# Gate rows spread by transfers, twelve identity products at the start, and table loads ahead of waits

## The edit

The eight products against `PickAll`, VectorE's four copies of their banks and the waits on them go. In their place SyncE writes the finished gate rows to DRAM and reads them back, broadcast to all partitions, before it issues the loads of W1 and W2. ScalarE's `setup` (copies of the modulation out of the banks) moves from ahead of the first normalisation to behind it. TensorE runs twelve 128x128 products of the identity ahead of the modulation's products. Each table load moves ahead of the waits of its function.

```diff
+            sp.wait_ge(s["rows_fin"], 1)
+            sp.dma_start(gate_dram.rearrange("o (b n) -> (o b) n", b=B), Wmod[0:B, 0:2 * D]).then_inc(s["gate_row"], 16)
+            sp.wait_ge(s["gate_row"], 16)
+            sp.dma_start(Gate[:].rearrange("p b j d -> p (b j d)"), gate_dram.to_broadcast([P, B * 2 * D])).then_inc(s["gate"], 16)
             sp.dma_start(W1[:, :, 1, :].bitcast(F32), w1T).then_inc(s["w1_in"], 16)
...
             def root(b, k, mv, lnv, out):
+                table(LOG)
...
                 wait(act, mv, C * b + C)
-                table(LOG)
...
                 root(b, 0, "mv1", "lnv1", "rstd1")
-                if b == 0:
-                    setup()
...
                 ins.then_inc(s["xhat1"], 1)
+                if b == 0:
+                    setup()
...
             def sex(b, u):
+                table(LOG)
                 wait(act, "sh", b + 1)
                 wait(act, "w01", b)
-                table(LOG)
...
+                    table(GELU)
                     wait(act, "h_ps", j * HB + (n + 1))
-                    table(GELU)
...
             def scan(b, u):
-                if b == 0:
-                    spread()
...
-                wait(dve, "gate", 4)
+                wait(dve, "gate", 16)
...
+            def warm(n):
+                for i in range(n):
+                    mm(bWarm[:, 0:P], Id, Id, start=True, stop=True)
+            pe.wait_ge(s["ident"], 1)
+            warm(WARM[0])
             pe.wait_ge(s["wmod_in"], 16)
...
             def gl(b, u):
...
                 mm(bGl[:], Wgl[:], HT[:], start=True, stop=True).then_inc(s["gl_ps"], 1)
-                if b == 0:
-                    gate_rows()
```

More of the change, by code:

```diff
@@ L50 @@
 CLOSED = [(TOP * T * (B - 2 + k) + E * (BT - 1)) // BT for k in range(CLASSES - 1)]
+WARM = (12, 0)
 RW = D + 2
@@ L58, in build_program @@
     y_dram = nc.dram_tensor("expert_out", (TOP * N, D), F32, kind="Internal").ap()
+    gate_dram = nc.dram_tensor("gate_rows", (1, B * 2 * D), F32, kind="Internal").ap()
     with ExitStack() as ctx:
@@ L81, in build_program @@
         PadAt = sb("PadAt", [P, E], I32)
-        Gate = sb("Gate", [P, 2, B, D])
+        Gate = sb("Gate", [P, B, 2, D])
         XR = [sb(f"XR{r}", [P, BH, RW]) for r in range(RING)]
@@ L178, in build_program @@
         YS += [QB[:].rearrange("p h t -> p (h t)").rearrange("p (r h d) -> p r h d", h=BH, d=D)[:, r] for r in range(EB - TURN)]
-        PickAll = O[0:B].rearrange("b c v -> b (c v)").rearrange("b (k p) -> b k p", k=B)
         a_ctx.close()
@@ L195, in build_program @@
         bSetup, bRows, bWgl = psT, psS0, pjB
-        bGate = [psS0, pjB, psS1, psD]
+        bWarm = psD
         CNT = C * E
@@ L222, in build_program @@
         names = ("c_in wmod_in gl_in proj_in attn_in w1_in w2_in xin0 xin1 xin2 ident_a ident const hmask count0 "
-                 "silu_act silu_dve cols_ps cols rows_all_ps rows_all rows_ab rows_mul rows_fin pick_all gate_ps gate "
+                 "silu_act silu_dve cols_ps cols rows_all_ps rows_all rows_ab rows_mul rows_fin gate_row gate "
                  "wgl_ps wgl neg_b wo_fin bn1 mv1 lnv1 rstd1 nmr xhat1 xT1 hT gl_ps relu gl_sb ex1 ln1 cum dif fd "
@@ L529, in n1 @@
                 ins.then_inc(s["xhat1"], 1)
+                if b == 0:
+                    setup()
             def ht(b, u):
+                if b == 0:
+                    act.wait_ge(s["cols"], 4)
                 wait(act, "xT1", b + 1)
@@ L596, in sg @@
             def sg(b, u, c):
+                table(SILU)
                 wait(act, "vg_ps", C * b + c + 1)
                 wait(act, "o_sb", 2 * (b - 2) + c // 2 + 1)
-                table(SILU)
                 nc.scalar.activation(Sg[u][:, c, :], bV[c][:, DV:], ACT.Silu).then_inc(s["sg"], 1)
@@ L611, in sq @@
                 if b == 0:
-                    act.wait_ge(s["gate_ps"], 4)
+                    act.wait_ge(s["gate_row"], 16)
                 nc.scalar.activation(Sq[:, 2 * half:2 * half + 2, :], bO[half][:].rearrange("p (c v) -> p c v", c=2),
@@ L720, in setup @@
                 v.tensor_scalar(NegGb[:], Gb[:], -1.0, None, ALU.mult).then_inc(s["neg_b"], 1)
-                dve.wait_ge(s["ident"], 1)
-                v.tensor_copy(PickAll, IdRw[0:B, 0:B].rearrange("b (k o) -> b k o", o=1).to_broadcast([B, B, P])).then_inc(s["pick_all"], 1)
                 dve.wait_ge(s["rows_all"], 1)
@@ L734, in setup @@
                 dve.wait_ge(s["count0"], 1)
[L736 to L741, removed]
             def low(n):
@@ L899, in wob @@
                 wait(dve, "wo_fin", 1)
-                wait(dve, "gate", 4)
+                wait(dve, "gate", 16)
                 wait(dve, "at_ps", b)
-                v.tensor_tensor(WoB[:], Wo[:], Gate[:, 0, b, :].rearrange("p (o d) -> p o d", o=1).to_broadcast([P, 2, D]),
+                v.tensor_tensor(WoB[:], Wo[:], Gate[:, b, 0, :].rearrange("p (o d) -> p o d", o=1).to_broadcast([P, 2, D]),
                                 ALU.mult).then_inc(s["wo_b"], 1)
@@ L1096, in combine @@
                 dve.wait_ge(s["ysum"], b + 1)
-                gb = Gate[:, 1, b, :].rearrange("p (o d) -> p o d", o=1).to_broadcast([P, C, D])
+                gb = Gate[:, b, 1, :].rearrange("p (o d) -> p o d", o=1).to_broadcast([P, C, D])
                 v.tensor_tensor(Y[:, b, 0, :, :], Y[:, b, 0, :, :], gb, ALU.mult).then_inc(s["ygb"], 1)
@@ L1125, in _ @@
             mm(bWgl[:, 0:DK], W1kT[:], W2k[:], start=True, stop=True).then_inc(s["wgl_ps"], 1)
[L1126 to L1138, removed]
+            warm(WARM[1])
             def T1(b, u):
@@ L1148, in gl @@
                 wait(pe, "pt", C * b - 3)
+                if b == 0:
+                    pe.wait_ge(s["cols"], 4)
+                    pe.wait_ge(s["rows_all"], 1)
+                    pe.wait_ge(s["wgl"], 1)
                 wait(pe, "hT", b + 1)
                 mm(bGl[:], Wgl[:], HT[:], start=True, stop=True).then_inc(s["gl_ps"], 1)
-                if b == 0:
-                    gate_rows()
             def q(b, u):
@@ L1176, in vp @@
                     wait(pe, "o_sb", 2 * b - 1)
-                    wait(pe, "gate", 3 if b == 0 else 0)
                 elif c == 2:
                     wait(pe, "pt", C * b - 2)
-                    wait(pe, "gate", 4 if b == 0 else 0)
                 else:
```

## The computation

```python
mod = (_silu(L0_c) @ L0_wmod).reshape(L0_c.shape[0], 6, 1, -1)
sa, ca, ga, sb, cb, gb = (mod[:, 0], mod[:, 1], mod[:, 2], mod[:, 3], mod[:, 4], mod[:, 5])
ga = (2 * (ga >= 0) - 1) * jnp.maximum(jnp.abs(ga), 0.25)
gb = (2 * (gb >= 0) - 1) * jnp.maximum(jnp.abs(gb), 0.25)
h = _layernorm(x, axis=-1) * (1 + ca) + sa
x = x + ga * _L0_attn_ref(h, ...)
h = _layernorm(x, axis=-1) * (1 + cb) + sb
x = x + gb * _L0_ffn_ref(h, ...)
```

## The kernel as it stood

| | |
|---|---|
| time, median of 3 runs | 383.25 us (382.97 to 385.56) |
| profiled execution | 381.84 us, span 379.1 us |
| busy: TensorE, VectorE, ScalarE, GpSimd | 327.6, 253.7, 246.6, 172.8 us |
| ScalarE's table loads | 22, 28.2 us in all, 10.7 us of idle time before them |
| table loads in the chain that ended last, from 208 to 252 us | 11.7% |
| W1 and W2 loads, issue to landing | 8.5 and 12.8 us |

### Profiler output for the unedited kernel

The page is one execution under the profiler, slowest core; times in us unless marked ns, Lnnn a source line. Parts: engine busy times, 40 slices in busy tenths (PEclk is TensorE's granted clock), DMA queues, the critical chain, the costliest instruction groups (busy, mean ns, idle before and its releaser), DMA issues.

```text
span 379.1 us, 8457 instructions
## 1 busy us (share of the span) xinstructions
PE 327.6 (86%) x2302; PEld 282.6 (75%) x2303; DVE 253.7 (67%) x821; ACT 246.6 (65%) x563; POOL 172.8 (46%) x212
## 2 busy tenths in 40 slices
PE   3798899898998989989796497889999999999930
PEld 2447678595785948859486497889999999999930
DVE  4366999999999979779875845376343334444962
ACT  3639598788987889787672276575655565556610
POOL 5000000450714417054170273457888887776770
PEclk9999999999999999999998789999999999999985
DMA  6880000010100101001012031123543322226734
GB/s 179 271 327 3 0 0 3 15 43 1 45 16 21 39 0 42 17 22 37 1 51 63 12 103 44 43 62 92 166 113 94 92 76 85 79 66 217 255 109 138
DMA packets 27414, 28.85 MB, mean 76 GB/s; under 512 B 4285, under 2 KB 22112, under 8 KB 27248
## 3 DMA queue, kind: packets, MB, share of 16 engines
q1 hardware_dynamic: 22832, 19.92, 17.7%
q0 software_dynamic: 4544, 8.47, 6.8%
HBM read 16.62 MB, written 12.67 MB: 77 GB/s over the span
## 4 chain that ended last, share of the span: by engine, by line
PE 58%; DVE 20%; issue 9%; ACT 5%; POOL 3%; DMA 3%; DVEq 1%; POOLq 0%; SPq 0%; ACTq 0%
PE ps L1346 15%; PE ps L1213 5%; PE ps L1332 5%; PE ps L1334 4%; PE ps L1333 4%; PE ps L1272 4%; POOL expert_out L465 3%; PE ps L1186 3%; DVE O L895 2%; PE ps L1263 2%; DVE Ms L890 2%; DVE PT L858 2%; PE ps L1248 2%; PE ps L1136 2%; PE ps L1222 2%
## 5 line engine op out<-in xcount | busy, mean ns | idle before, releaser
L454 POOL DMA_INDIRECT expert_rows<-HR,SlotI x64 | 71.5, 1117 | 21.2 <-issue 20.9
L465 POOL DMA_INDIRECT expert_out<-YS,Ids x62 | 67.3, 1085 | 19.8 <-issue 18.6
L1346 PE MATMUL ps<-W,G 128*128 x624 | 75.9, 275 | 0.0
L442 POOL TENSOR_TENSOR PadP<-IdRw 128x1 f32<-128x1 f32 x47 | 11.9, 253 | 139.9 <-DVE HR L942 126.3
L1346 PEld LDWEIGHTS ps<-W,G 128*128 128x128 f32 x624 | 73.1, 192 | 0.0
L1332 PE MATMUL ps<-XThi,W1b 128*128 128x256 f32 x156 | 48.0, 308 | 8.6 <-ACT G L657 4.9
L1056 DVE CAST W1b<-W 128x1024 fp32r x39 | 27.5, 704 | 35.1 <-PE ps L1334 28.1
L657 ACT ACTIVATE G<-ps 128x512 f32<-128x512 f32 x78 | 46.4, 598 | 6.2 <-PE ps L1334 0.6
L1333 PE MATMUL ps<-XTlo,W1b 128*128 128x256 f32 x156 | 44.5, 285 | 0.0
L1334 PE MATMUL ps<-XThi,W1b 128*128 128x256 f32 x156 | 44.5, 285 | 0.0
L674 ACT ACTIVATE YS<-ps,Ids 128x128 f32<-128x128 f32 x62 | 19.4, 365 | 34.8 <-PE ps L1346 33.6
(11 more groups left out here) (197 smaller groups left out, 650.1 us busy)
## 6 DMA issues: line engine op xcount, KB each, us to landing
XR<-expert_rows SPq DMA_DIRECT2D x39, 130.0 KB, 2.3
Y<-expert_out SPq DMA_DIRECT2D x8, 512.0 KB, 5.5
W<-in_w1T SPq DMA_DIRECT2D x1, 2048.0 KB, 8.5
W<-in_w2T SPq DMA_DIRECT2D x1, 2048.0 KB, 12.8
out<-X SPq DMA_DIRECT2D x8, 256.0 KB, 3.8
expert_rows<-PadRow SPq DMA_DIRECT2D x9, 130.0 KB
expert_rows<-HR,SlotI POOLq DMA_INDIRECT x64, 2.4
expert_out<-YS,Ids POOLq DMA_INDIRECT x62, 2.5
```

Of the source, the lines that this page charges most:

```text
L454: nc.gpsimd.indirect_dma_start(rows_dram, bass.IndirectOffsetOnAxis(ap=SlotI[u][:, k, c:c + 1], axis=0), HR[u][:, k, c, :], None, bounds_c ...
L465: nc.gpsimd.indirect_dma_start(y_dram, bass.IndirectOffsetOnAxis(ap=Ids[to][:, half, 0:1], axis=0), YS[to][:, half, :], None, bounds_check ...
L1346: ins = mm(bank_y(j, r)[:, half * D:(half + 1) * D], G[r % 2][:, k, t], w2, start=(k == 0), stop=(k == KH - 1))
```

## On the chip

New time over old: 0.9671, so faster.

The changed kernel takes 371.06 us (369.77 to 371.38), against 383.11 us (381.94 to 385.56) for the kernel before; the ratio is 0.9671, 95% interval 0.9619 to 0.9723. The profiled execution took 371.2 us, with a span of 369.1 us (379.1 before). The traced execution of before was the quickest of those taken of it (381.84 us), so the traces show 10.0 us of gain where the medians show 12.05.

What follows compares the result with a forecast made beforehand. Two stretches were taken to decide: the chain from first norm to scan, and the handover from attention to experts. From 383.25 us, 6 us at the start and 3.8 us of table loads gave 373.5 us, range 370 to 378 us.

Steps and rivals of the forecast that it cites:

- 6 us at the start: From the first norm to the scan: removing the gate products and quickening the first projections saves 6 us, nearly all reaching the end.
- three table loads: At the handover from attention to experts: three loads of 1.28 us fit into idle time on the chain, saving 3.8 us.
- Gate products off the path: At the start: without TensorE's gate products and VectorE's copies, the first scan follows the logarithm, 5.3 us earlier.
- The first projection "about when it was or a little earlier": At the start: identity products cost TensorE some microseconds, but the first norm no longer waits behind ScalarE's setup.
- The faster pace: At the first projections: if identity products bring TensorE's faster pace there, one to three microseconds more are saved.
- the value projection, forecast 7 us earlier: At the start: without the gate products, the value, key and query projections start 7 us earlier.
- the steady pipeline gains nothing: In the steady pipeline: little idle time precedes the table loads, so moving them adds no saving there.
- The strongest way to no gain: Second sequence: DRAM round trip delays W1 or gates, stalling some 10 us, ending near 383.5 us; within 1% had chance 0.06.

## Review

### Why the prediction came out right

The forecast was 373.5 us, from 6 us at the start and 3.8 us at three table loads; measured were 371.06 us. Between the two traces the gain was 10.0 us, against 9.8 forecast. The main cause is the start, where the gate products no longer stand ahead of the first scan: that scan moved from 22.89 to 15.41 us and the second from 38.62 to 31.29 us, so 7.3 us of the 10.0 were there before the third sequence began. The other part lies at the handover from attention to the experts, with 3.3 us (36.73 against 33.39 us, from VectorE's seventh count of tokens per expert to ScalarE's activation of the sixth expert block). That the sum fits the traces within 0.2 us is partly luck: the start was put 1.3 us too low, the loads 0.5 us too high, and some 0.6 us of the two parts' 10.6 did not reach the end. By the medians the gain, 12.05 us, is 2.3 us more than forecast.

**Gate products off the path, forecast 5.3 us.** Right where the products stand as they stood. With the transfers alone, and neither identity products, nor the earlier normalisation, nor moved loads, the first scan came at 17.41 us, 5.48 us earlier, the second 6.6 us earlier, and the span fell by 5.1 us. It is not an amount that adds to the rest, though. With the products put back into the otherwise changed kernel the scan came at 17.49 us, 2.1 us later than the changed kernel's, and the time rose by about 1 us (ratio 0.9700 against 0.9671, within the noise of both). The products then started at 11.01 us in place of 15.06 and took 5.83 us in place of 7.19. TensorE ran faster at the start of that execution than in the other traces with identity products, so the 2.1 us flatter the products: behind its own logarithm the scan came 3.2 us late, against 5.3 us in the kernel before.

**The first projection "about when it was or a little earlier", which made the start 6 us.** This term was sized too small, and the reason given for it was half right. The projection started 2.1 us earlier (10.95 against 13.05 us). That is the normalisation, which no longer stands behind ScalarE's setup: with the setup put back ahead of it the scan came at 17.82 us, 2.4 us later. It is not the identity products: without them the scan came at 15.31 us and the time was the same (ratio 0.9652 against 0.9671). The faster pace that the forecast hoped they would bring to the first projections didn't come in the changed kernel: the projection's pair took 1.95 us, about the 2.07 us of before. Of the four kernels traced with identity products it came in one, that with the gate products back (1.10 us). The start was worth 7.3 us, not 6, and the value projection, forecast 7 us earlier, started 9.5 us earlier (12.69 against 22.18 us).

**Three table loads, forecast 3.8 us.** The mechanism was right, the size a little high. In the five traces with the loads ahead of the waits, the handover stretch took 33.4 to 34.0 us, also where the loads were all that was changed (33.53 us); in the three with the loads behind the waits it took 36.7 us twice and 38.1 us once. The first of the three loads gave 0.84 us and not 1.28. By the chain that ended last, the second-layer products of the first expert block began here, before and after:

```profile
221.78 1.79 PE ps L1346 x16
```

```profile
213.97 1.85 PE ps L1334 x16
```

That is 7.81 us, and 6.97 us of it were there at the count scan (210.81 and 203.84 us). The first-layer products between start at once now, but at half the pace (0.21 us each in the chain, where before those behind the load took 0.12). The other two loads gave 2.5 us together, about their length. That the steady pipeline gains nothing was right too: one sequence took 23.46 or 23.47 us with the loads ahead or behind. In the changed kernel the loads' idle time fell from 10.7 to 1.2 us in all. With only the loads put back behind their waits 3.6 us of time came back, give or take 2.7.

The Trainium skill, page "ScalarE: Activation LUTs", section "What ACT_TABLE_LOAD costs", gives a table load 1283 ns, which the 22 loads here show, and adds about 1380 ns of drain for a switch. No row here shows that second part: a load that started at 217.85 us in the kernel before was followed by its activation at 219.14 us, 1.29 us later. By the page's whole figure three hidden switches would be worth about 8 us, an estimate from that page; the stretch shows 3.3.

**The strongest way to no gain, transfers through DRAM that hold up the W1 load or deliver the gates too late.** It didn't occur. The gates landed near 21.1 us, 8 us ahead of their first reader, and W1 near 27.1 us, 5 us ahead of its own.

**What the sum leaves out.** The medians differ by 2 us more than the traces. The traced execution of before had a mean granted clock of 0.971; fourteen other executions of it, in two later comparisons, had 0.957 to 0.965 and spans of 380.4 to 384.4 us. A low clock in some stretch therefore is the likely difference, but no trace of such an execution of the kernel before was taken, so this stays open.

### What to carry to other kernels

Products that spread small rows over all partitions can be dear by their place: behind the first gate projection and ahead of all else they held up TensorE, VectorE and ScalarE, while a transfer through DRAM did the same work with 8 us to spare. Put a function table's load ahead of the wait of the operation that needs it, wherever ScalarE idles there; in the steady pipeline it cost nothing here (23.46 or 23.47 us per sequence either way), and the three such waits on the chain gave 3.3 us in all, 1.28 us being one load's length. Before adding two savings on one chain, ask where the scan (or whatever ends it) would be limited next: removing the products and moving the normalisation were worth 5.5 us and 2.4 us at the scan, but in the one trace with everything ahead of the products earlier they held the scan 3.2 us behind the logarithm, not 5.3.

### What the runs showed of the hardware

The profile gives TensorE's granted clock as a share of full speed, and at the start it shows 1.00 although the products run at half the pace (2.07 us for a pair at 13 us, 1.02 us at 27.5 us, both in stretches shown as 1.00). There the duration of a product tells the pace, 1.2 or 2.4 GHz, and the column doesn't.

Twelve identity products brought the fast pace, but in three of four traces it didn't last to the work that needed it. In the changed kernel the modulation's products ran faster behind them (1.15 us for eight, 1.87 us before), then TensorE idled 1.02 us, and the gate projection ran at half the pace again, with clock 0.63 from 10 to 14 us. Between 21 and 24.6 us it was down once more, at 0.54, after a pause from 18.0 to 20.1 us. Without the identity products the projections ended later, at 19.0 us, so the pause was shorter; the clock showed no fall, and the second scan came 0.96 us earlier. Whether the pause decided isn't shown, since the two kernels also differ ahead of it. The stretches of the two, with the clock as the third column from the end, first of the changed kernel:

```profile
20.00:25.00 5.00, 4.33 (x12) 2.63 (x13) 3.29 (x14) 4.99 (x11) 0.00 (x0) 0.66 1.03 393
```

```profile
20.00:25.00 5.00, 3.83 (x21) 2.81 (x22) 3.37 (x15) 4.99 (x12) 0.00 (x0) 1.00 1.10 422
```

The Trainium skill, page "TensorE: Matmul & The Clock Gate", section "What's actually happening", says that the clock is set by how busy the engine has lately been, at 1.2 GHz when idle and 2.4 GHz when busy; these traces agree in the two paces (1.95 and 1.02 us for the same pair).

The same instructions ran at another pace in another execution. The identity products, with the same TensorE work ahead of them, took 5.49 us in three traces and 4.67 us in the fourth, and the gate projection behind them took 1.95 to 2.05 us in the three and 1.10 us in the fourth. Later in the kernel the clock was 1.00 from 229 to 249 us in the kernel before, and 0.68 from 230 to 234 us with the same loads behind a faster start. Three such falls cost 1.3 to 1.7 us each: 38.06 - 36.7 in the handover stretch, 2.2 - 0.85 between the second and the third scan with only the loads moved, and 0.96 + 0.70 from the second scan to the seventh count scan without the identity products. That is as much as several parts of this change, so the marks of a stage in the trace told here what times of whole executions couldn't. What sets off such a fall isn't shown.
